# Where the maxima, the convolution steps and the split of Wo stand in an attention-and-convolution kernel

### What is the reference?

```python
def attention(x, mask, Wq, Wo):
    q = transpose(x, (0, 2, 1)) @ Wq.T
    qh = q.reshape(B, T, NH, dk).transpose(0, 2, 1, 3)
    scores = scale * einsum('bhqd,bhkd->bhqk', qh, qh)
    logits = (scores * cmask + (1.0 - cmask) * NEG) * rmask
    ctx = einsum('bhqk,bhkd->bhqd', softmax(logits), qh)
    return transpose(ctx.transpose(0, 2, 1, 3).reshape(B, T, D) @ Wo.T, (0, 2, 1))

def conv(x, w):          # K taps, causal, one weight per channel of its layout
    return conv_general_dilated(x, w, (1,), [(K - 1, 0)],
                                dimension_numbers=('NHC', 'HIO', 'NHC'), feature_group_count=C)

x = x + attention(x, cond, Wq, Wo)
x = x + conv(x, cond[:, None, :])
```

### Which lines change?

A unit's maxima pieces stand in its first two batches only (three and three in units 0 to 3, two and two in units 4 and 5); `normalise` follows the second batch on VectorE, and the low part of a context follows the next unit's first maximum. The convolution steps of VectorE start at unit 5 instead of unit 2. GpSimd's additions and the stores are dealt out again. The rows of `x` are loaded ahead of Wo, and Wo is split a chunk at a time over units 0 to 3. The row of mean values is made by four float32 products instead of twelve float32r products, without a split of the mean. Some tiles change their PSUM bank.

```diff
@@ -34,19 +34,20 @@
 VALUE_TILES = (0, 1, 2), (3, 4)
 PROBS = 6
 X_PAIR, O_BANK, N_BANK = 4, 6, 7
-PIECES = (1, 1, 1), (1, 0, 1), (1, 0)
+PIECES = 4 * (((1, 1, 1), (1, 1, 1), (0, 0)),) + 2 * (((1, 0, 1), (1, 0, 1), (0, 0)),) + \
+    2 * (((0, 0, 0), (0, 0, 0), (0, 0)),)
 KINDS = "T", "Q", "M", "V", "SH", "S", "O", "W", "C", "F", "MEAN", "MB", "DEN"
 TENSOR_TILES, POOL_TILES, LAST_TENSOR = (0, 2, 4), (7,), 4
 SPREAD_AT = PAIRS - 1, PAIRS, PAIRS + 1
 TAP_ORDER = (PAD,) + tuple(range(PAD))
 CONV_STEPS = [(j, tap) for tap in TAP_ORDER for j in (5, 6)] + [(j, tap) for j in (1, 3) for tap in TAP_ORDER]
-CONV_BY = (0, 0, 0), (0, 0, 0), (0, 0, 2), (3, 5, 7), (9, 11, 12), (13, 15, 16), (18, 20, 22), (24, 24, 24)
+CONV_BY = 5 * ((0, 0, 0),) + ((2, 5, 8), (11, 14, 17), (20, 22, 24))
 EXTRAS = [(j, None) for j in (5, 6, 0, 1, 2, 3, 4, 7)] + [(7, tap) for tap in range(PAD)]
-EXTRAS_BY = 0, 2, 2, 4, 8, 10, 13, 15
+EXTRAS_BY = 0, 0, 0, 2, 5, 8, 12, 15
 MADE = [(j, tap) for j, tap in EXTRAS if j < NT or tap is not None]
 PRODUCTS = 3
-MADE_BY = (0, 0, 0), (0, 0, 0), (0, 0, 0), (0, 1, 2), (3, 4, 5), (5, 6, 7), (8, 9, 10), (11, 12, 12)
-STORES = (), (), (), (), (), (5, 6), (), (0, 1), (7, 2, 4, 3)
+MADE_BY = (0, 0, 0), (0, 0, 0), (0, 0, 0), (0, 0, 1), (2, 3, 3), (4, 5, 5), (6, 8, 9), (10, 11, 12)
+STORES = (), (), (), (), (), (), (0,), (5, 6), (1, 7, 2, 4, 3)
 GROUPS = (0, 1), (1, 3), (3, 5), (5, TT)
 FOUND_BANKS = 3, 1, 3, 1
 WARM = 2, 2, 3, 2
@@ -324,11 +325,11 @@
     sp.dma_start(m.mask[:], m.maskT).then_inc(m.mask_in, 16)
     sp.dma_start(m.wq_t[:], m.wqT.rearrange("(c p) n -> p c n", p=P)).then_inc(m.wq_in, 16)
     sp.wait_ge(m.rows_in[SHORT // P], 16)
-    sp.dma_start(m.wo_t[:], m.woT.rearrange("(c p) n -> p c n", p=P)).then_inc(m.wo_in, 16)
     for n in range(2):
         chunks = slice(2 * n, 2 * n + 2)
         sp.dma_start(m.x_by_channel[:, chunks, :],
                      m.x.rearrange("(c p) n -> p c n", p=P)[:, chunks, :]).then_inc(m.x_in[n], 16)
+    sp.dma_start(m.wo_t[:], m.woT.rearrange("(c p) n -> p c n", p=P)).then_inc(m.wo_in, 16)
     sp.dma_start(m.wo_by_row[:], m.wo.rearrange("(c p) n -> p c n", p=P)).then_inc(m.wo_rows_in, 16)
 
 
@@ -1069,9 +1070,9 @@
         side = {(0, 0): [(("Q", 2, 0), N_BANK), (("Q", 2, 1), 4)],
                 (0, 1): [(("Q", 3, 0), N_BANK), (("Q", 3, 1), 4)],
                 (0, 2): [(("F",), N_BANK)],
-                (1, 0): [(("V", 1, 0), 4), (("V", 1, 1), 5), (("MEAN",), N_BANK)],
-                (2, 0): [(("V", 2, 0), 4), (("V", 2, 1), 5), (("MB",), N_BANK)],
-                (3, 0): [(("V", 3, 0), 4), (("V", 3, 1), 5)],
+                (1, 0): [(("MEAN",), N_BANK), (("V", 1, 0), 4), (("V", 1, 1), 5)],
+                (2, 0): [(("V", 2, 0), N_BANK), (("V", 2, 1), 4), (("MB",), 5)],
+                (3, 0): [(("V", 3, 0), N_BANK), (("V", 3, 1), 4)],
                 (5, 1): [(("W", 0), 4)],
                 (5, 2): [(("W", 1), 5), (("A", 0), None)],
                 (6, 0): [(("W", 2), 4)],
@@ -1089,7 +1090,7 @@
         for u in range(UNITS):
             for b, steps in enumerate(BATCHES):
                 self.pieces[u, b] = []
-                for spot, count in enumerate(PIECES[b]):
+                for spot, count in enumerate(PIECES[u][b]):
                     self.pieces[u, b].append(pieces[:count])
                     pieces = pieces[count:]
                 self.side[u, b] = [key for key, _ in side.get((u, b), [])]
@@ -1157,7 +1158,6 @@
         r.neg_max = sb("neg_max", [P, 2, 2, 2, 3])
         r.neg_wide = sb("neg_wide", [P, 2, 3, P], F32R)
         r.xbar = sb("xbar", [P, DC])
-        r.xbar_hi, r.xbar_lo = sb("xbar_hi", [P, DC], F32R), sb("xbar_lo", [P, DC], F32R)
         r.attended_mean = sb("attended_mean", [P, DC])
         r.tap_diag = [sb("tap_diag", [P, TAPS, P], F32R)]
     return r
@@ -1290,8 +1290,8 @@
     def output_rows(j, pairs):
         if pairs[0] == 0:
             claim(("W", j))
-            pe.wait_ge(m.wo_high, 1)
-            pe.wait_ge(m.wo_low, 1)
+            pe.wait_ge(m.wo_high, DC)
+            pe.wait_ge(m.wo_low, DC)
         pe.wait_ge(m.ctx_low, PAIRS if j < 3 else PAIRS + pairs[-1] + 1)
         w = m.banks[order.banks["W", j][0]]
         for p in pairs:
@@ -1317,12 +1317,10 @@
     def mean_values():
 
         s = claim(("MEAN",))
-        pe.wait_ge(m.xbar_high, 1)
-        pe.wait_ge(m.xbar_low, 1)
+        pe.wait_ge(m.channel_mean, DC)
         for c in range(DC):
-            for n, (mean, wq) in enumerate(((r.xbar_hi, m.wq_hi), (r.xbar_lo, m.wq_hi), (r.xbar_hi, m.wq_lo))):
-                last = nc.tensor.matmul(s, mean[:, c:c + 1].to_broadcast([P, P]), wq[:, c, :],
-                                        start=c == 0 and n == 0, stop=c == DC - 1 and n == 2)
+            last = nc.tensor.matmul(s, r.xbar[:, c:c + 1].to_broadcast([P, P]), m.wq_t[:, c, :],
+                                    start=c == 0, stop=c == DC - 1)
         made(last, ("MEAN",))
 
     def mean_row():
@@ -1442,9 +1440,9 @@
             nc.scalar.activation(m.x_by_channel[:, c, :], m.x_by_channel[:, c, :], ACT.Copy, scale=1.0 / T,
                                  accum_out=r.xbar[:, c:c + 1]).then_inc(m.channel_mean, 1)
 
-    def high_of_means():
-        act.wait_ge(m.channel_mean, DC)
-        nc.scalar.activation(r.xbar_hi[:], r.xbar[:], ACT.Copy).then_inc(m.xbar_high, 1)
+    def high_of_wo(c):
+        act.wait_ge(m.wo_in, 16)
+        nc.scalar.activation(m.wo_hi[:, c, :], m.wo_t[:, c, :], ACT.Copy).then_inc(m.wo_high, 1)
 
     def mean_row():
         s = made(("MB",))
@@ -1510,9 +1508,6 @@
         high_of_rows(i)
     for key in order.opening:
         work(key)
-        if key == ("Q", 1, 0):
-            act.wait_ge(m.wo_in, 16)
-            nc.scalar.activation(m.wo_hi[:], m.wo_t[:], ACT.Copy).then_inc(m.wo_high, 1)
     for u in range(UNITS):
         for b, steps in enumerate(BATCHES):
             for i in steps:
@@ -1523,10 +1518,10 @@
                 raw_context(u - 1)
             if b == 2 and u:
                 high_of_context(u - 1)
-            if u == 0 and b:
-                channel_means(b - 1)
-            if (u, b) == (0, 2):
-                high_of_means()
+            if u == 0 and b < 2:
+                channel_means(b)
+            if u < DC and b == 2:
+                high_of_wo(u)
             products_to(MADE_BY[u][b])
             for turn, at in enumerate(SPREAD_AT):
                 if u == at:
@@ -1561,10 +1556,6 @@
         low, high = (r.q_parts[:, p, n, a * HALF:(a + 1) * HALF] for n in range(2))
         taken(nc.vector.tensor_tensor(low, s[:, 0:HALF], f32(high), ALU.subtract), ("Q", p, a))
 
-    def low_of_mean():
-        dve.wait_ge(m.xbar_high, 1)
-        nc.vector.tensor_tensor(r.xbar_lo[:], r.xbar[:], f32(r.xbar_hi[:]), ALU.subtract).then_inc(m.xbar_low, 1)
-
     def mean_through_wo(chunks):
         values = made(("MEAN",))
         dve.wait_ge(m.wo_rows_in, 16)
@@ -1629,6 +1620,7 @@
             else:
                 dve.wait_ge(m.extra_added, EXTRAS.index((j, None)) + 1)
             dve.wait_ge(m.taken["MB"], 1)
+            dve.wait_ge(m.wo_low, DC)
             ins = nc.vector.tensor_scalar(y, x, m.last_tap[:, j:j + 1], None, ALU.mult)
         else:
             dve.wait_ge(m.conv, CONV_STEPS.index((j, tap - 1 if tap else PAD)) + 1)
@@ -1663,14 +1655,12 @@
             combine(0)
     for u in range(UNITS):
         for b, steps in enumerate(BATCHES):
-            for key in order.maxima(u, b):
+            for n, key in enumerate(order.maxima(u, b)):
                 work(key)
+                if n == 0 and b == 0 and 1 < u <= PAIRS + 1:
+                    low_of_context(u - 2)
             for v in order.closing(u, b):
                 combine(v)
-            if b == 2 and u:
-                normalise(u - 1)
-            if (u, b) == (1, 0):
-                low_of_mean()
             if u == 1 and b < 2:
                 mean_through_wo((2 * b, 2 * b + 1))
             if (u, b) == (1, 1):
@@ -1684,9 +1674,11 @@
                 work(key)
             if (u, b) == (0, 1):
                 choose(nc, dve, m, len(GROUPS) - 1)
-            if b == 2 and u:
+            if b == 2 and u > PAIRS:
                 low_of_context(u - 1)
             conv_to(CONV_BY[u][b])
+            if b == 1 and u:
+                normalise(u - 1)
     normalise(UNITS - 1)
     low_of_context(UNITS - 1)
     add_attended(4)
@@ -1710,6 +1702,11 @@
         else:
             pool.wait_ge(m.conv, CONV_STEPS.index((j, PAD - 1)) + 1)
         scatter(j)
+
+    def low_of_wo_chunk(c):
+        pool.wait_ge(m.wo_high, c + 1)
+        nc.gpsimd.tensor_tensor(m.wo_lo[:, c, :], m.wo_t[:, c, :], f32(m.wo_hi[:, c, :]),
+                                ALU.subtract).then_inc(m.wo_low, 1)
 
     def extra(n):
 
@@ -1731,7 +1728,6 @@
         ins = nc.gpsimd.tensor_tensor(to, to, more, ALU.add)
         ins.then_inc(m.extra_added, 1)
 
-    low_of_wo(nc, pool, m)
     done = 0
     for u in range(UNITS):
```

(4 more changed lines are left out.)

### Where does the old version spend its time?

One profiled execution on the slowest core, in us unless ns is written; L12 is line 12 of the kernel. 1 busy time (PEld: TensorE's weight loads), 2 busy tenths in 40 slices (PEclk: granted clock), 3 DMA queues, 4 the chain that ended last, 5 costly groups with the idle time before them and its releaser, 6 DMA issues.

```text
span 189.6 us, 2688 instructions; the slowest of 8 cores (187.3 to 189.6 us)
## 1 busy us (share of the span) xinstructions
PE 147.8 (78%) x986; PEld 107.3 (57%) x986; DVE 112.0 (59%) x190; ACT 77.5 (41%) x150; POOL 89.7 (47%) x79
## 2 busy tenths in 40 slices
PE   0899995979959866997499709917999999985740
PEld 0478974967647435764376405715777777753620
DVE  6965567334673584038755987885075448755860
ACT  3545171335951352344337252825635354620110
POOL 5370028307580740198035832567448529858230
PEclk9999997599999995589757985985699999999785
DMA  4564999100060000000000000000001100002302
GB/s 82 159 175 105 234 290 307 45 0 0 0 166 6 2 0 0 3 0 0 0 0 3 2 0 0 0 5 0 0 0 55 59 0 0 5 0 111 114 36 85
DMA packets 3571, 9.71 MB, mean 51 GB/s; under 512 B 480, under 2 KB 480, under 8 KB 3552
## 3 DMA queue, kind: packets, MB, share of 16 engines
q1 hardware_dynamic: 2272, 5.25, 10.0%
q0 software_dynamic: 1280, 4.23, 7.4%
HBM read 7.38 MB, written 2.10 MB: 50 GB/s over the span
## 4 chain that ended last, share of the span: by engine, by line
PE 54%; DVE 24%; issue 7%; DMA 7%; ACT 3%; POOL 2%; POOLq 0%; DVEq 0%
PE pair L1265 12%; PE bank L1276 8%; PE pair L1299 8%; PE pair L1313 7%; DVE bank L1600 7%; DVE neg_max_short L1581 6%; PE pair L1237 5%; DMA weights_then_rows<-woT 4%; DVE weights_then_rows L1635 4%; PE pair L1225 3%; PE bank L1215 2%; DMA xg<-x_rows,token_at 2%; PE pair L1215 2%; PE bank L1286 2%; DVE bank L1603 2%
## 5 line engine op out<-in xcount | busy, mean ns | idle before, releaser
L1749 POOL TENSOR_TENSOR prob_sum_short<-prob_sum_short,prob_short 128x768 f32<-128x768 f32 (+1 forms) x24 | 35.1, 1462 | 39.0 <-ACT prob_short L1424 37.6
L1581 DVE TENSOR_REDUCE neg_max_short<-pair 128x2 f32<-128x576 f32 x40 | 29.9, 755 | 27.5 <-PE pair L1237 27.5
L1424 ACT ACTIVATE prob_short<-pair,tail 128x768 f32<-128x768 f32 (+1 forms) x40 | 28.7, 737 | 33.0 <-PE pair L1265 33.0
L1237 PE MATMUL pair<-q_parts_short 64*128 64x288 f32 x80 | 16.7, 429 | 18.7 <-DVE neg_max_short L1581 17.4
L1265 PE MATMUL pair<-q_parts_short 64*128 64x384 f32 (+1 forms) x240 | 29.4, 360 | 0.0
L1635 DVE SCALAR_TENSOR_TENSOR weights_then_rows<-xg,weights_then_rows 128x512 f32<-128x512 f32 x28 | 28.7, 1041 | 0.4
L1276 PE MATMUL bank<-prob_short,v_short 128*64 128x384 f32 (+1 forms) x160 | 27.1, 455 | 0.0
L1237 PEld LDWEIGHTS pair<-q_parts_short 64*128 64x128 f32 x80 | 8.7, 218 | 31.8 <-DVE neg_max_short L1581 22.4
L1265 PEld LDWEIGHTS pair<-q_parts_short 64*128 64x128 f32 x240 | 23.4, 232 | 2.5 <-issue 1.9
L1749 POOL TENSOR_TENSOR prob_sum_short<-prob_short 128x768 f32<-128x768 f32 (+1 forms) x8 | 11.8, 1474 | 12.7 <-ACT prob_short L1424 12.7
L1600 DVE RECIPROCAL bank<-bank 128x384 f32<-128x384 f32 (+1 forms) x8 | 15.7, 1958 | 2.5 <-PE bank L1286 2.5
(11 more groups left out here) (129 smaller groups left out, 247.7 us busy)
## 6 DMA issues: line engine op xcount, KB each, us to landing
x_by_channel<-x SPq DMA_DIRECT2D x2, 1024.0 KB, 12.9
weights_then_rows<-wqT SPq DMA_DIRECT2D x1, 1024.0 KB
weights_then_rows<-woT SPq DMA_DIRECT2D x1, 1024.0 KB, 8.2
wo_by_row<-wo SPq DMA_DIRECT2D x1, 1024.0 KB, 16.5
xg<-x_rows,token_at POOLq DMA_INDIRECT x8, 3.8
out<-weights_then_rows,token_at POOLq DMA_INDIRECT x8
mask<-maskT SPq DMA_DIRECT2D x1, 4.0 KB, 1.9
```

The costliest lines, as they stand in the source:

```text
L1237: last = nc.tensor.matmul(s[:, hh, 0:HALF], high[:, i * P:(i + 1) * P], high[:, a * HALF:(a + 1) * HALF], start=True, stop=True)
L1424: taken(nc.scalar.activation(r.prob[:, step % PROBS, :, 0:nq], s[:, :, 0:nq], ACT.Exp, bias=m.tail[:, i:i + 1], scale=SCALE), ("S", u, i))
L1581: taken(nc.vector.tensor_reduce(r.neg_max[:, u % 2, a, :, i - tiles_of(u)[0]], s[:, :, 0:HALF], AX.X, ALU.max, negate=True), ("M", u, i, a))
L1749: nc.gpsimd.tensor_tensor(total, first, r.prob[:, step % PROBS, :, 0:nq], ALU.add).then_inc(m.summed, 1)
```

### How fast was the old version?

| what | us |
|---|---|
| time, median of 3 runs | 193.17 (192.57 to 193.74) |
| time of the profiled execution | 191.68 |
| its span, slowest core | 189.6 |
| PE busy | 147.8 (78%) |
| DVE busy | 112.0 (59%) |
| POOL busy | 89.7 (47%) |
| ACT busy | 77.5 (41%) |
| chain that ended last: share of PE, DVE | 54%, 24% |
| piece of that chain at 17.22: DMA of Wo | 8.17 |
| piece of that chain at 25.41: ACT, high part of Wo | 1.92 |
| granted TensorE clock, 62 to 78, 78 to 95, 95 to 112, 112 to 127, 127 to 140 | 0.87, 0.80, 0.80, 0.68, 0.61 |
| granted TensorE clock, 140 to 155 and 155 to 167 | 1.00, 1.00 |

### Faster or slower?

Faster: a run takes 8.6% less time than it did.

The full change took 176.63 us (175.86 to 177.56) against 193.0 us (192.57 to 193.74): a ratio of 0.9145, 95% interval 0.9077 to 0.9213. The profiled execution's span fell from 189.6 to 174.2 us. Some executions were disturbed, with some cores at a lower clock than the others; medians include them, ratios and their intervals do not.

What follows compares the result with a forecast made beforehand. The prediction took a loop between TensorE and VectorE to bound units 1 to 4. Gains of 20 us (waits, clock, mean, Wo) less 3 us (bank waits, late steps) took 193.2 to about 176 us, range 168 to 185 us.

Steps and rivals of the forecast that it cites:

- Three quarters of 16.1 us of waits go (12 us), and 4 us of clock come back: Ends of units 1 to 4: 12 of TensorE's 16.1 us of waits for VectorE go; a busier TensorE regains about 4 us.
- 3 us from the mean and 1 us from Wo: Unit 1 loses about 3 us without the mean's 2.31 us subtraction; ScalarE's opening without Wo's high part gives 1 us.
- Short waits for the pair of banks, 1.5 us: Units 0 to 3: six maxima in two batches add 0.4 us of waits in each, about 1.5 us in all.
- Most of the late convolution steps fit, 1.5 us: Last three units: twelve moved steps, 12.5 us, mostly fit VectorE's free time; delayed maxima and normalising cost 1.5 us.
- The rival for a slower kernel: Last units: TensorE waits for all 12.5 us of convolution steps, earlier waits only halve (8 us): about 198 us; slower 0.08.

### Why was the prediction right, and which of its terms were not?

The time, 176.63 us, is the forecast of 176 us almost exactly, and the mechanism of the gain is the one that was named. That the number fits so well is partly luck: two terms of the sum were far off and cancelled. The loop of the middle units gave more than was counted, and the convolution steps that were moved late took back far more.

**The main cause of the outcome.** TensorE had waited at the end of units 1 to 4 for VectorE, which had the normalising (a reciprocal of 2.5 us and what follows it) and convolution steps in its list ahead of the maximum that frees the next PSUM pair. The change clears both out of the way. Between the denominators of unit 0 and those of unit 4 the kernel before took 73.7 us and the kernel after 51.0 us: TensorE's idle time there fell from 18.3 to 5.5 us, its busy time from 55.4 to 45.6 us. Nearly all of that gain is had with only the order of maxima and normalising and the convolution lists (51.6 us). Neither does it by itself: the new order alone left 62.3 us, and the kernel took 185.87 us; the lists alone left 68.5 us, and it took 192.34 us; both together took 183.85 us. The two parts act on the same waits, and each leaves the other's work in front of the maximum: with the order alone, waits of 2.5, 3.1 and 1.8 us stayed behind convolution steps, with the lists alone, waits of 2.1 to 3.1 us stayed behind the reciprocal.

**"Three quarters of 16.1 us of waits go (12 us), and 4 us of clock come back" was right in mechanism, right in size for the waits and too small for the clock.** TensorE's idle time fell by 12.8 us, what is left being short waits and 1.27 and 0.85 us in unit 5. The clock gave back 9.9 us of TensorE's busy time, not 4: its granted clock was 1.00 from the start of unit 1 to that of unit 5, and 0.97 over the stretch instead of 0.75. Of the stretch's 22.6 us, this term had 16. One reading of the prediction was wrong: the pair of products took 0.61 instead of 0.40 us after three of the four long waits, not after each (after the first, of 2.19 us, it took 0.40).

**"3 us from the mean and 1 us from Wo" had the wrong base.** The order of the side products is part of the change, and it put the mean first in unit 1, where nothing covers VectorE's subtraction of the split mean. With the order alone, TensorE waited 3.2 us there instead of 1.0 and all twelve products ran at the lower clock, instead of the first eight; the stretch up to the first denominators became 4.3 us longer. The mean in float32 does away with this: with its split alone put back, the full change took 184.09 us instead of 176.63, so it is worth 7.5 us in the new order, of which some 4 to 5 us only make good what the new place of the mean would cost. Against the kernel before, all changes up to the first denominators are worth 1.7 us (0.9 us between the medians of the eight cores), not 4. Wo and the loads put back alone gave 177.7 us: about 1 us, as forecast, though within the spread.

**"Short waits for the pair of banks, 1.5 us" was about right.** In units 1 to 3 the kernel after has ten such waits of 0.15 to 0.22 us, 1.6 us in all; the 12.8 us of idle time are net of most of them.

**"Most of the late convolution steps fit, 1.5 us" is the step that failed.** From the denominators of unit 6 to the end the kernel after needs 8.5 us more (30.5 instead of 22.0 us on the slowest cores; 6.3 us more between the medians of the eight cores). VectorE is busy for 15.8 of the 17.0 us of the last unit; its list comes to the last two reciprocals late, TensorE stands for 4.4 us, and the end then runs at a granted clock of 0.57 (before, 0.92 on the slowest core and 0.78 to 0.85 on the others). With the eight steps of tile 1 left out of VectorE's list, the wait was 0.85 us, as before, the last unit 13.5 us, and the kernel took 169.93 us, 6.7 us less; between medians of the cores this is all of what the end had lost. The prediction weighed the steps at their mean of 1041 ns and by VectorE's idle time over long windows. It saw that they could delay normalising, but put only 1.5 us on it. Its own row near the last unit, VectorE busy for 9.83 of 12 us, left 2.2 us free, and that unit got seven steps instead of two: five ahead of one reciprocal and two ahead of the next, in an in-order list. They take 1.33 us each there beside GpSimd's additions (0.78 us without), and the clock was at half behind the long wait. How much of the 8.5 us is due to GpSimd and how much to the number of steps wasn't tried apart.

**The rival for a slower kernel** (the late steps stall TensorE for all of their 12.5 us and the early waits only halve) was right in its first half as a mechanism, at half to two thirds of its price (6.3 or 8.5 us), and wrong in the second. With the lists alone, both halves can be seen: 5.2 us were gained in the middle, 6.4 us were lost behind the denominators of unit 6.

### What carries over to other kernels?

Where one engine waits for another's in-order list, look at everything that stands in the list ahead of the releasing instruction; taking out one of two blockers gave 11.4 or 5.2 us here, both 22.1, so they have to be tried together. Work that is moved off a critical stretch has to be weighed at its new place, by the list it stands in and by its duration beside the engines that are busy there, not by an average. And a reordering can expose a dependency that used to be covered: here the mean's subtraction cost TensorE 1.0 us in one place and 3.2 us in another.

### What did the runs show of the hardware?

A subtraction of 128x4 elements took 2.31 us in the kernel before, 2.35 us with the order and the lists alone and 3.56 us with the mean split put back in the full change; in all three it ended 0.03 us after a GpSimd addition that had started after it, in the last one the second of two. The Trainium skill says in "SBUF — State Buffer", section "Who interferes with whom", that a VectorE instruction with two inputs in SBUF contends with a GpSimd instruction that reads SBUF, and that issue order decides which of the two blocks the other. The trace agrees on the contention (0.78 against 1.33 us for a convolution step with two SBUF inputs). That the subtraction, which stands first in the trace, came behind two GpSimd additions in a row is not what the section's rule of issue order leads one to expect; the trace does not show when either asked for the port.

On the slowest core of the kernel after, TensorE's granted clock was 0.50, the level of 1.2 GHz, for 15 us behind the 4.38 us wait: products of 512 columns stood 0.43 us apart, and the last tile's convolution took 6.5 us. On the slowest core of the kernel before, after waits of 0.85, 1.10 and 2.26 us, they stood 0.23 us apart and it took 4.0 us, so there the clock was at its full 2.4 GHz. The lengths of the waits do not decide this by themselves. With the same three waits the other seven cores of the kernel before ran part of that convolution at the lower level, and it took 5.5 us on each; in the kernel after all eight cores had a wait of 4.4 us, and on three of them the clock was back before the convolution, which took 4.0 us. What sets the difference between the cores was not shown.
